# One store of w*x, cut into eleven transfers of 16 down to 4 partitions

## What was changed

The one transfer of `linear`, 128 partitions, becomes eleven, issued one after the other by SyncE at the same place of its program. They take 16, 16, 15, 14, 13, 12, 11, 10, 9, 8 and 4 partitions in order. The wait at the end is for all eleven.

```diff
+    LINEAR_FROM = (0, 16, 32, 47, 61, 74, 86, 97, 107, 116, 124, 128)
...
                 if n == LINEAR_AT:
                     sp.wait_ge(linear_made, 1)
-                    sp.dma_start(linear_out.rearrange("(m p) f -> p m f", p=P), linear[:, :, :]).then_inc(linear_stored, DMA)
+                    for p0, p1 in zip(LINEAR_FROM, LINEAR_FROM[1:]):
+                        sp.dma_start(linear_out.rearrange("(m p) f -> p m f", p=P)[p0:p1, :, :],
+                                     linear[p0:p1, :, :]).then_inc(linear_stored, DMA)
...
-            sp.wait_ge(linear_stored, DMA)
+            sp.wait_ge(linear_stored, (len(LINEAR_FROM) - 1) * DMA)
```

## The program it belongs to

```python
linear = w * x
vv = v @ v.T
inter = jnp.einsum('bi,bj,ij->bij', x, x, vv)
return jnp.concatenate([linear, inter.reshape(B, -1)], axis=1)
```

## Baseline

| what | value |
|---|---|
| time, median of 3 runs | 340.06 us (339.97 to 340.91) |
| profiled execution, its own time | 340.77 us |
| profiled execution, its span | 339.0 us |
| written to HBM | 134.74 MB |
| mean rate over the span | 402 GB/s |
| TensorE, VectorE, ScalarE busy | 80%, 67%, 58% of the span |

### Profiler output for the unedited kernel

The page is one execution under the profiler, slowest core; times in us unless marked ns, Lnnn a source line. Parts: engine busy times, 40 slices in busy tenths (PEclk is TensorE's granted clock), DMA queues, the critical chain, the costliest instruction groups (busy, mean ns, idle before and its releaser), DMA issues.

```text
span 339.0 us, 2882 instructions
## 1 busy us (share of the span) xinstructions
PE 270.9 (80%) x766; PEld 118.1 (35%) x766; DVE 228.2 (67%) x547; ACT 197.0 (58%) x503; POOL 13.6 (4%) x20
## 2 busy tenths in 40 slices
PE   8999999999999888888987988898888899830000
PEld 6767644334334333323332432333332233300000
DVE  6878888888888667766776776677677668740000
ACT  2668788887667765555676555567755556760000
POOL 6710000000000000000000000000000000000000
PEclk9999999999999999999998999999999999995555
DMA  6999999999999999999999999999999999999993
GB/s 172 385 375 354 279 328 402 427 427 429 419 423 424 433 431 425 422 425 428 429 426 426 423 427 425 427 422 425 429 429 426 422 427 427 428 425 425 433 404 170
DMA packets 14800, 136.35 MB, mean 402 GB/s; under 512 B 1568, under 2 KB 2944, under 8 KB 7040
## 3 DMA queue, kind: packets, MB, share of 16 engines
q1 hardware_dynamic: 14464, 135.91, 97.8%
q10 hardware_dynamic: 320, 0.26, 0.3%
HBM read 1.43 MB, written 134.74 MB: 402 GB/s over the span
## 4 chain that ended last, share of the span: by engine, by line
DMA 57%; PE 24%; ACT 5%; issue 1%; SPq 1%; DVE 1%; ACTq 0%; DVEq 0%
DMA out_dram<-inter 57%; PE banks L422 16%; ACT inter L545 5%; PE banks L356 3%; PE banks L413 3%; PE banks L331 1%; SPq L260 1%; DMA v_sb<-in_L_rec_v_dram 1%; DVE inter L624 0%; PE banks L377 0%; PE banks L436 0%; PE banks L474 0%; PE banks L348 0%; PE banks L481 0%; PE banks L338 0%
## 5 line engine op out<-in xcount | busy, mean ns | idle before, releaser
L422 PE MATMUL banks<-moving,fixed 128*128 128x512 f32 (+1 forms) x512 | 221.4, 580 | 29.1 <-ACT inter L545 29.1
L545 ACT ACTIVATE inter<-banks,scales 128x256 f32<-128x256 f32 x480 | 184.5, 509 | 97.1 <-issue 78.1
L624 DVE SCALAR_TENSOR_TENSOR inter<-banks,scales,gram 128x256 f32<-128x256 f32 x480 | 192.6, 476 | 24.2 <-DMA out_dram<-inter 24.0
L422 PEld LDWEIGHTS banks<-moving,fixed 128*128 128x128 f32 x512 | 93.5, 190 | 154.8 <-ACT inter L545 76.4
L576 DVE TENSOR_TENSOR moving<-banks,vT 128x512 f32<-128x512 f32 (+1 forms) x32 | 21.1, 658 | 43.8 <-DMA out_dram<-inter 33.6
L356 PE MATMUL banks<-x_all,pick 32*128 32x512 f32 (+1 forms) x64 | 34.1, 613 | 0.0
L356 PEld LDWEIGHTS banks<-x_all,pick 32*128 32x128 f32 x64 | 9.4, 182 | 21.9 <-issue 21.0
L413 PE MATMUL banks<-sides 32*128 32x256 f32 x112 | 10.8, 406 | 0.0
L523 ACT ACTIVATE inter<-banks 128x512 f32<-128x512 f32 x14 | 7.6, 594 | 5.0 <-PE banks L413 5.0
L602 DVE COPY inter<-banks 128x512 f32<-128x512 f32 x14 | 9.0, 686 | 2.0 <-PE banks L413 1.9
L413 PEld LDWEIGHTS banks<-sides 32*128 32x128 f32 x112 | 7.8, 191 | 1.3 <-issue 0.7
(11 more groups left out here) (40 smaller groups left out, 23.2 us busy)
## 6 DMA issues: line engine op xcount, KB each, us to landing
out_dram<-inter SPq DMA_DIRECT2D x60, 2048.0 KB, 28.7
out_dram<-inter SPq DMA_DIRECT2D x6, 1024.0 KB, 7.9
out_dram<-inter SPq DMA_DIRECT2D x4, 256.0 KB, 3.2
out_dram<-inter SPq DMA_DIRECT2D x2, 512.0 KB, 3.7
x_rows<-in_r_x_dram SPq DMA_DIRECT2D x1, 512.0 KB, 5.4
x_all<-in_r_x_dram SPq DMA_DIRECT2D x1, 512.0 KB, 6.2
out_dram<-linear SPq DMA_DIRECT2D x1, 512.0 KB, 12.1
w_rows<-in_L_rec_w_dram ACTq DMA_DIRECT2D x1, 128.0 KB, 5.5
```

Of the source, the lines that this page charges most:

```text
L422: pe.matmul(STEPS[(k * MADE_STEPS + a) % len(STEPS)][:, 0:sets, :].rearrange("p s f -> p (s f)"), fixed[:, a, :, :].rearrange("p q c -> p ...
L545: move = act.activation(inter[:, slot_of(k, s), t * F:(t + 1) * F], STEPS[(k * MADE_STEPS + a) % len(STEPS)][:, s, :], ACT.Copy, scale=sca ...
L624: fill = dve.scalar_tensor_tensor(inter[:, slot_of(k, s), t * F:(t + 1) * F], SPREADS[k % 2][:, s, :], scales[:, t, eight(k, s):eight(k, s ...
```

## A guess before measuring

The stores on the 16 DMA engines were taken to bound the kernel, one or a few late engines setting its end. Engine 15's gain of 1.0 to 1.7 us, allowing for the next in line, became minus 1.4: 338.7 us, range 336.7 to 341.0.

## Timing with the edit

The edit cost 1.6% of the run time.

The change made the kernel slower: 346.11 us (median of 4 runs, 344.66 to 346.43) beside 340.49 us for the kernel before (339.97 to 342.0). The ratio is 1.0164, with a 95% interval of 1.0130 to 1.0197. The profiled execution took 346.43 us, its span is 344.6 us.

A forecast was written before the change was run, and what follows sets the result against it.

The forecast's parts named there:

- The stores bound the kernel: Whole kernel: SyncE's queue fills 97.8% of the 16 DMA engines' span; the chain of waits is DMA for 57%.
- The added issues cost little: SyncE at the w*x store: eleven issues of about half a us each end near 28 us; next store was at 27.74.
- The engines had work until 34.7 us: After the head: engines have work until 22.6 + 12.1 = 34.7 us, so the added issues cost little.
- the way to the other side: End: late engines are low-numbered, 340.9 us, or over 0.3% up with late next stores; chance of slower by over 0.3% 0.17.
- The shares of the engines: w*x store: eight partitions per engine become eleven on engines 0 to 3, falling to two on engine 15.
- the gain of 1.0 to 1.7 us at the end: End of kernel: engine 15 stores six partitions less, at 0.16 to 0.28 us each; late engines taken as high-numbered.

## Review

### Why the prediction was wrong

The forecast was 338.7 us, 1.4 us below the 340.06 us of the kernel before; the kernel took 346.11 us beside 340.49. The main cause of the measured outcome is the hold on SyncE: the eleven issues kept it for 10.45 us, so the first 2 MB store of a set was issued 5.4 us later behind the head than before, and the 16 DMA engines, which bound the kernel, moved 2,060 KB less between 30 and 65 us. That is 4.8 us at the 426 KB per us of the rest of the span. Holding that first store of a set back to 32.42 us, with w*x stored in one transfer, gave a ratio of 1.0231 (1.0169 to 1.0292); the change itself gave 1.0164 (1.0130 to 1.0197).

Point by point:

- *The stores bound the kernel, by the 97.8% that SyncE's queue fills.* Right, and it is why the loss stayed: from 65 us on both kernels move 426 GB/s, and nothing made later could catch up.
- *"The added issues cost little", half a microsecond each, ending near 28 us.* This is the step that failed: the eleven took 10.45 us and the last began at 33.6 us. Half a microsecond is what a set's store takes in the kernel before when it is issued alone (mostly 0.54 us). Right behind another one it took 1.33 to 1.89 us there (27 such stores, median 1.38 us). Of the eleven, the first six took 1.17 to 1.84 us each while the engines had work; the last four took 0.30 to 0.34 us each, when the engines stood idle for about half of the time. So the price went with the work that the engines had; the traces do not tell what an issue waits for. The size is not it: eight transfers of 16 partitions held SyncE for 9.52 us, 1.2 us each, while the one of 128 partitions took 1.37 us (2.23 us in the run with the delay).
- *The engines had work until 34.7 us, when w*x had landed.* Too kind as well. That is when the last part of w*x had landed; most engines were done sooner. With the first store of a set held back to 32.42 us and w*x in one transfer, which landed at 34.3 us, the packets filled only 0.3 of the engines' time between 32 and 34 us; with the eleven it was 0.6. The bound lies lower: a first store issued at 28.82 us, 1.6 us later behind the head than before, cost nothing (ratio 0.9975, 0.9937 to 1.0014), and one at 32.42 us cost 2%.
- *What a dry queue would cost.* The prediction had only "a late start" as a part of the way to the other side, at 340.9 us. The loss up to 38 us, where the engines were idle for 1.9 us, is the smaller part, 1.5 us. The larger part, 3.3 us up to 65 us, came with engines that were busy all the time: the 16 KB packets begun at 34 to 42 us took a median of 1232 ns in place of 872 ns, where 611 ns is what they take later. The idle time does not set this part by its length: with eight even transfers the engines were idle for 0.6 us only, and the ratio was 1.0187.
- *The shares of the engines.* That a transfer of n partitions, 16 at most, goes to n engines fits the trace: the 112 additional packets are what eleven transfers make with one closing packet for each engine used, 16 + 16 + 15 + 14 + 13 + 12 + 11 + 10 + 9 + 8 + 4 = 128 in place of 16. (The Trainium skill, "DMA: Bandwidth & Descriptors", section "Why a DMA increments its semaphore by 16 and not by 1", has such a count for each engine used; the trace agrees, by those 112.) Which engines end late is in no row, and the gain of 1.0 to 1.7 us at the end did not show: the last engines still end 4 to 5 us behind the middle ones. Even shares, as eight transfers of 16 partitions, did not take the loss away either (ratio 1.0187, 1.0137 to 1.0238).

The splitting has a cost of its own that is not fully parted from the hold on SyncE. With three transfers at the old place and the others behind the first four stores of sets, the first store was on time and a ratio of 1.0092 (1.0055 to 1.0130) remained; there the second store was late, and 1 KB packets ran among those of 16 KB. The unsplit store of w*x moved among the sets' stores cost 2% too (ratio 1.0215, 1.0146 to 1.0284), as did the eleven at that place (1.0185, 1.0143 to 1.0227), so what costs there is w*x itself, in its 1 KB packets, and not the number of transfers.

Why the 16 KB packets are slow after small packets or after a dry stretch is open. That the engines then begin in step and hinder each other is a reading that no run here tests, and the traces fit it in part. Between 34 and 42 us, in the three kernels with a dry stretch, packets begin within 100 ns of each other 2.0 to 2.6 times as often as if they were spread evenly; in the kernel before and with the short delay it is 0.8 to 1.0 times, and 1.2 to 1.8 times in the two kernels with w*x moved among the sets' stores, which have no dry stretch. But from 42 to 46 us it is 1.1 times in the first three, and the packets there are still slow, a median of 1039 ns with the change.

### What to carry to other kernels

Where one queue's issues feed engines that must never run dry, price a split transfer by the time its issues keep the next large transfer from being issued, and compare that with the work still queued, without the transfer that is being split. Measure an issue where it stands behind another: here a set's store issued alone mostly took 0.54 us, and one right behind another a median of 1.38 us, both to be read in the trace of the kernel before. And look at what follows a dry stretch: here about a third of the loss arose around the idle time and two thirds in the slow packets behind it.

### What the runs showed of the hardware that was not expected

Half a megabyte of 1 KB packets among stores of 16 KB packets lowered the rate from 427 to 374 GB/s over 28 us, with the DMA engines busy all the time, whether it came in one transfer or in eleven (377 GB/s). The 1 KB packets themselves were short, 46 ns at the median, 22 GB/s for an engine; the 16 KB packets beside and behind them, 611 ns otherwise, took up to 1784 ns beside the one transfer and 2451 ns beside the eleven. Such a slow stretch follows the head in every kernel here, the one before among them (365 GB/s between 38 and 65 us).
